# A recurrent attention and mixture-of-experts block: set-up without a barrier, and other PSUM banks for the last batch's late stage

## The edit

Loads wait on semaphores of their own, w1 and v1 land in `probs` instead of `hid`, and the meeting is gone: each consumer waits for what it reads. Memsets of q_st and k_st are done as 32-bit words, on VectorE and at GpSimd's start. The set-up's q, k and logits use ps_s. Phase constants, the split of v1, and the rows for W1 are made inside batch 0 (SET_AT), whose score units come later (UNIT_FIRST), and the ten warming products are left out in batch 0. In the last late stage the FFN uses the banks of ps_s; the products with w1g run chunk by chunk of the context into ps_u; and the sums over the context are made by columns of products in ps_y instead of additions on GpSimd.

```diff
+BF16_ONES = 1.0019378662109375
...
+        w1_in_sb = probs[:, 0, :, :].rearrange("p a n -> p (a n)")
+        v1_in_sb = probs[:, 1, 0:2, :].rearrange("p a n -> p (a n)")
...
+        def f_bank(b, n):
+            return d_bank[(n + 1) % 2] if b + 1 < B else ps_s[:, n % 2, :]
+
+        def y_bank(b, n):
+            return d_bank[(n + 1) % 2] if b + 1 < B else ps_s[:, 2 + n % 2, :]
+
+        def g_bank(b, t):
+            bank = d_bank[t // 2] if b + 1 < B else x_bank[t // 2]
+            return bank[:, t % 2 * G1:(t % 2 + 1) * G1]
...
+        PE_LAST = dict(back=0, on=1, att=4, yT=5, mag=5, lg=5, ph=6, f=(7, 8, 9, 11, 13, 14, 17, 19), y=(11, 12, 15, 16, 19, 21, 22, 23), stats=26, hidden=(26, 30), gT=(30, 30), mlp=32, cols=(21, 25, 25, 25), hid=(21, 23, 26, 29))
...
+        ACT_LAST = dict(gate=2, hT=0, yT=4, tg=5, turns=14, sqrt=7, relu=(6, 8, 8, 10, 11, 14, 17, 18), w=(12, 13, 14, 14, 15, 18), squares=20, mix=28, gelu=29, gT=(30, 31))
...
+        DVE_LAST = dict(sums=0, norm=0, x1=2, yn=3, split=3, sg=5, acc=4, phase=7, residue=9, rank=9, cw2=10, wgt=11, wc=12, mem_r=12, mem_i=16, recip=13, mem=17, rot_a=19, rot_b=26, share=(22, 22), var=26, ga=28, out=29)
...
+        POOL_LAST = dict(scale=3, xin=3, c0=4, sigmoid=5, c1=8, rot=19, sum01=22, sumsq=23, sum23=22, mixed=(14, 15, 16, 17, 18), var=23, ynb=24)
+        UNIT_FIRST = (7, 7, 7, 7, 8, 8, 8, 9, 9, 11, 12, 13, 14, 16, 18, 18, 18, 19, 20, 22, 24, 25, 26, 27, 28, 29, 30, 31, 31, 32, 33, 33)
+        SET_AT = dict(trig=6, v_hi=6, v_lo=9, scale=8, consts=17, rows=19, w1g=22, sin=7)
...
-            e.dma_start(hid[:, 0:4, :], w1.rearrange("p (a n) -> p a n", a=4)).then_inc(w_in, 16)
+            e.dma_start(w1_in_sb, w1).then_inc(w1_in, 16)
...
-            e.dma_start(hid[:, 4:6, :], v1.rearrange("p (a n) -> p a n", a=2)).then_inc(w_in, 16)
-            e.dma_start(w2_sb[:, :, :], w2.rearrange("p (c d) -> p c d", c=C0)).then_inc(v_in, 16)
-            e.dma_start(v2_sb[:, :, :], v2.rearrange("p (c d) -> p c d", c=E1)).then_inc(v_in, 16)
...
-            e.wait_ge(set_pool, 1)
+            e.dma_start(w2_sb[:, :, :], w2.rearrange("p (c d) -> p c d", c=C0)).then_inc(w2_in, 16)
+            e.dma_start(v1_in_sb, v1).then_inc(v1_in, 16)
+            e.dma_start(v2_sb[:, :, :], v2.rearrange("p (c d) -> p c d", c=E1)).then_inc(v2_in, 16)
+
+            e.wait_ge(q_zero, 1)
...
-            e.wait_ge(set_pool, 2)
+            e.wait_ge(k_ones, 1)
             for r in range(ROUNDS):
                 stack(0, r)
-            e.wait_ge(met, 4)
-            for n in go:
-                e.sem_inc(go[n], 1)
...
-        def meet(e, name):
-            e.drain().then_inc(met, 1)
-            e.wait_ge(go[name], 1)
...
-            nx = per_batch[0]
-            e.wait_ge(first_in, 16)
-            next_T(nx)
-            next_q(nx)
-            next_k(nx)
-            next_zT(nx)
-            next_logits(nx)
...
-            meet(e, "pe")
+            def head():
+
+                nx = per_batch[0]
+                e.wait_ge(first_in, 16)
+                e.wait_ge(w.nz_ok, nx.nz_ok + 1)
+                transposed(lambda t: z[:, t, :], into(ps_y), ident, w.nzT_ps)
+                e.wait_ge(w.nT_ok, nx.nT_ok + 1)
+                e.matmul(ps_s[:, 0, :], wq, nT[:, :], start=True, stop=True).then_inc(w.qkv_ps, 1)
+                e.wait_ge(w.nzs_ok, nx.nzs_ok + 1)
+                transposed(lambda t: zs[:, t, :], into(ps_m), ident, w.zT_ps)
+                e.matmul(ps_s[:, 1, :], wk, nT[:, :], start=True, stop=True).then_inc(w.qkv_ps, 1)
+                e.wait_ge(w.xT_ok, nx.xT_ok + 1)
+                logits(ps_s[:, 3, :], w.lg_ps)
+
+            def set_rows():
+
+                e.wait_ge(scaled, 1)
+                for c in range(CTX):
+                    i = e.matmul(ps_m[:, 0:G1], ones[:, :], w1g[:, c, :], start=c == 0, stop=c == CTX - 1)
+                for c in range(CTX):
+                    e.matmul(ps_y[:, 0:G1], fr[:, 0, c * P:(c + 1) * P], w1m[:, c, :], start=c == 0, stop=False)
+                e.matmul(ps_y[:, 0:G1], ones[0:1, :], rows_sb[:, 0:G1], start=False, stop=True)
+                i = e.matmul(ps_y[:, G1:G1 + D], ones[0:1, :], rows_sb[:, G1:G1 + D], start=True, stop=True)
+                i.then_inc(rows_ps, 1)
+
+            head()
+
+            def columns_of(s_, src, start, stop):
+
+                for t in range(NT):
+                    i = e.matmul(ps_y[:, 2 * t + s_:2 * t + s_ + 1], src[:, t * P:(t + 1) * P], mean_col[:, :],
+                                 start=start and t == 0, stop=stop and t == NT - 1)
+                return i
...
                             e.wait_ge(w.hi2_ok, d.hi2_ok + 1)
+                        if n == 0 and more:
                             e.wait_ge(w.tg_ok, d.tg_ok + 1)
-                        elif n == 1:
+                        elif n == 1 and more:
                             e.wait_ge(w.ph_ok, d.ph_ok + 1)
-                        elif n < 4:
+                        elif 2 <= n and (n < 4 or not more):
                             e.wait_ge(w.r_ok, d.r_ok + n - 1)
-                        else:
+                        elif n >= 4:
                             e.wait_ge(w.yc2_ok, d.yc2_ok + n - 3)
-                        f32r_product(d_bank[(n + 1) % 2], v1_hi, v1_lo, n, y_hi, y_lo,
+                        f32r_product(f_bank(b, n), v1_hi, v1_lo, n, y_hi, y_lo,
                                      w.lo2_ok if n == 0 else None, d.lo2_ok + 1, w.f_ps)
                     if kind == "y" and q == at["y"][n]:
                         e.wait_ge(w.a_ok, d.a_ok + n + 1)
-                        if n < 6:
+                        if n < 6 and more:
                             e.wait_ge(w.r_ok, d.r_ok + n + 3)
-                        else:
+                        elif n >= 2:
                             e.wait_ge(w.yc2_ok, d.yc2_ok + n - 1)
-                        bank = d_bank[(n + 1) % 2]
+                        bank = y_bank(b, n)
...
-                if q == at["stats"]:
+                for c in range(CTX):
+                    if not more and q == at["hid"][c]:
+                        if c < 2:
+                            e.wait_ge(w.c01_ok, d.c01_ok + c + 1)
+                        else:
+                            e.wait_ge(w.ri_ok, d.ri_ok + c - 1)
+                        for t in range(NT):
+                            i = e.matmul(g_bank(b, t), ctxt[:, c, t * P:(t + 1) * P], w1g[:, c, :],
+                                         start=c == 0 and t % 2 == 0, stop=c == CTX - 1 and t % 2 == 1)
+                            if c == CTX - 1 and t % 2:
+                                i.then_inc(w.g_ps, 1)
+                    if not more and q == at["cols"][c]:
+                        if c == 0:
+                            e.wait_ge(w.tg_ok, d.tg_ok + 1)
+                            e.wait_ge(w.c01_ok, d.c01_ok + 2)
+                            columns_of(0, ctxt[:, 0, :], True, False)
+                            columns_of(0, ctxt[:, 1, :], False, False)
+                        elif c == 1:
+                            e.wait_ge(w.sq_ok, d.sq_ok + 2)
+                            columns_of(1, squares[:, 0, :], False, False)
+                            columns_of(1, squares[:, 1, :], False, False)
+                        else:
+                            e.wait_ge(w.ri_ok, d.ri_ok + c - 1)
+                            i = columns_of(0, ctxt[:, c, :], False, c == 3)
+                            if c == 3:
+                                i.then_inc(w.st_ps, 1)
+                if more and q == at["stats"]:
...
                         e.wait_ge(w.hi_ok, of.hi_ok + loop + 1)
+                    if b == 0 and loop == 0 and c in (0, 4):
+                        e.wait_ge(w1_split, 2 if c else 1)
...
+                    if b == 0 and loop == 0 and ex == 0:
+                        e.wait_ge(w2_in, 16)
...
+                    if not b and q == SET_AT["consts"]:
+                        set_rows()
...
-                        for c in range(WARM):
+                        for c in range(WARM if b else 0):
...
-                        if UNIT_AT[n] == q:
+                        if (UNIT_AT if b else UNIT_FIRST)[n] == q:
...
+                        else:
+                            e.wait_ge(w1g_set, 1)
...
-            e.wait_ge(w_in, 32)
-            e.copy(w1_hi[:, :], hid[:, 0:4, :].rearrange("p a n -> p (a n)"))
-            e.copy(v1_hi[:, :], hid[:, 4:6, :].rearrange("p a n -> p (a n)")).then_inc(hi_set, 1)
-            e.wait_ge(set_up, 8)
-            a(sin_phi[:, :], ws[:, :], ACT.Sin)
-            a(cos_phi[:, :], ph_abs, ACT.Sin, bias=half_pi[:, :], scale=-1.0)
...
-            a(o_sb[:, 0:1], tiny[:, :], ACT.Silu)
-            meet(e, "act")
+            def head():
+
+                nx = per_batch[0]
+                e.wait_ge(set_up, 1)
+                a(o_sb[:, 0:1], tiny[:, :], ACT.Silu)
+                e.wait_ge(w.nzT_ps, nx.nzT_ps + 1)
```

(181 more changed lines are left out.)

27 lines of the change are left out of this document (removed).

## The program it belongs to

```python
xn = layernorm(x)
s = attention(xn)                    # 16 heads of 8 channels
g = silu(ffn0(xn))                   # 2 loops of: rmsnorm, top 2 of 4 groups, 1 of 2 experts in each, 256 hidden
x = x + s * g

xn = layernorm(x)
mag = sigmoid(xn @ W_mag.T + b_mag) * 5
phi = random_phases * position * 0.01
mem_r = cumsum(mag * xn * cos(phi)) / sqrt(cumsum(mag) + 1e-8)      # mem_i with sin
phi_q = phi + xn @ W_q.T + b_q                                      # rotates mem_r, mem_i to ret_r, ret_i
context = concat([xn * cos(phi), xn * sin(phi), ret_r, ret_i])      # 4 chunks of 128
h = gelu((layernorm(context) * ln_g + ln_b) @ W1.T + b1)
s = xn + h @ W2.T + b2
g = silu(ffn1(xn))                   # sigmoid router, top 2 of 8 experts, relu squared, 128 hidden
x = x + s * g
```

## The kernel as it stood

| What | us |
|---|---|
| median of 3 runs | 1270.76 |
| the profiled execution's own time | 1269.64 |
| its span in the profile | 1267.8 |
| TensorE busy | 1116.1 (88%) |
| VectorE busy | 868.5 (69%) |
| ScalarE busy | 772.1 (61%) |
| GpSimd busy | 417.8 (33%) |
| TensorE busy from 0 to 50 us | 16.25 |
| TensorE busy from 1240 to 1268 us | 15.57 |

### One profiled run, no edit

The page is one execution under the profiler, slowest core; times in us unless marked ns, Lnnn a source line. Parts: engine busy times, 40 slices in busy tenths (PEclk is TensorE's granted clock), DMA queues, the critical chain, the costliest instruction groups (busy, mean ns, idle before and its releaser), DMA issues. The chain is left out here.

```text
span 1267.8 us, 19084 instructions
## 1 busy us (share of the span) xinstructions
PE 1116.1 (88%) x6980; PEld 727.3 (57%) x6980; DVE 868.5 (69%) x1911; ACT 772.1 (61%) x1443; POOL 417.8 (33%) x352
## 2 busy tenths in 40 slices
PE   2689999899989999899999999899998999899775
PEld 1566457672667546673576636674476826675254
DVE  6557569855896658955697648966698657975272
ACT  2234767558654777558664686547774586647762
POOL 4022224431535115341335215251154314241043
PEclk9898999899999999999999999999999999999978
DMA  4100020001100020001100020000200011000000
GB/s 179 60 1 2 27 61 1 2 10 58 30 1 3 10 86 1 3 1 44 52 1 2 11 67 20 1 3 23 73 1 3 3 53 34 1 3 11 1 1 9
DMA packets 21572, 30.10 MB, mean 24 GB/s; under 512 B 2628, under 2 KB 17349, under 8 KB 21221
## 3 DMA queue, kind: packets, MB, share of 16 engines
q1 hardware_dynamic: 21480, 28.89, 7.1%
HBM read 20.07 MB, written 8.81 MB: 23 GB/s over the span
## 5 line engine op out<-in xcount | busy, mean ns | idle before, releaser
L1305 DVE TENSOR_REDUCE smax<-ps_s 128x2 f32<-128x1024 f32 x256 | 305.3, 1219 | 105.6 <-PE ps_s L587 104.3
L827 ACT ACTIVATE probs<-ps_s 128x1024 f32<-128x1024 f32 x256 | 244.5, 1024 | 46.5 <-PE ps_s L649 46.0
L571 PE MATMUL ps_u<-w_sb,hid 128*128 128x128 f32 x2048 | 249.8, 276 | 17.7 <-ACT hid L813 9.8
L571 PEld LDWEIGHTS ps_u<-w_sb,hid 128*128 128x128 f32 x2048 | 243.4, 192 | 37.3 <-ACT hid L813 19.8
L813 ACT ACTIVATE hid<-ps_u 128x512 f32<-128x512 f32 x256 | 151.6, 598 | 174.2 <-PE ps_u L414 173.4
L892 POOL TENSOR_TENSOR z<-z,part_y 128x512 f32<-128x512 f32 x96 | 125.1, 1303 | 224.9 <-ACT part_y L799 222.9
L799 ACT ACTIVATE part_y<-ps_u,cw 128x128 f32<-128x128 f32 x384 | 109.7, 370 | 89.7 <-PE ps_u L571 89.7
L662 PE MATMUL ps_u<-probs,v_aug 128*32 128x512 f32 x1024 | 136.4, 605 | 7.1 <-ACT probs L827 7.1
L410 PE MATMUL ps_u<-x_hi,w_hi 128*128 128x512 f32 x256 | 125.5, 490 | 14.3 <-SPq L348 8.3
L649 PE MATMUL ps_s<-q_st,k_st 64*128 64x512 bf16 x512 | 90.4, 385 | 24.2 <-ACT probs L827 22.0
L587 PE MATMUL ps_s<-k_st,q_st 64*128 64x512 bf16 x512 | 91.5, 394 | 15.3 <-DVE smax L1305 15.3
(11 more groups left out here) (262 smaller groups left out, 1866.0 us busy)
## 6 DMA issues: line engine op xcount, KB each, us to landing
scr_q<-work SPq DMA_DIRECT2D x8, 384.0 KB, 4.2
scr_k<-work SPq DMA_DIRECT2D x8, 384.0 KB, 2.5
q_st<-scr_q SPq DMA_DIRECT2D x32, 96.0 KB
k_st<-scr_k SPq DMA_DIRECT2D x32, 96.0 KB
x_next<-in_x SPq DMA_DIRECT2D x8, 256.0 KB, 2.8
q_st<-scr_q SPq DMA_DIRECT2D x32, 64.0 KB
k_st<-scr_k SPq DMA_DIRECT2D x32, 64.0 KB
out<-outb SPq DMA_DIRECT2D x8, 256.0 KB, 2.3
```

Source lines behind the costliest of these rows:

```text
L571: i = e.matmul(bank[:, t * P:(t + 1) * P], hid[:, m % RING, t * P:(t + 1) * P], w2_sb[:, m, :], start=c == 0, stop=c == 1)
L827: a(probs[:, v % 2, 2 * pair:2 * pair + 2, :], ps_s[:, 2 * pair:2 * pair + 2, :], ACT.Exp, scale=float(HD) ** -0.5).then_inc(w.p_ok, 1)
L1305: e.tensor_reduce(smax[:, t, first:first + 3:2], ps_s[:, bank:bank + 2, :], AX.X, ALU.max).then_inc(w.max_ok, 1)
```

## On the chip

The kernel now needs 2.5% less time.

The changed kernel takes 1237.95 us, the median of four runs (1236.69 to 1238.01), beside 1269.42 us for the kernel before, run with it (1266.62 to 1272.01). The ratio is 0.975, with a 95% interval of 0.9726 to 0.9774. The profiled execution took 1238.01 us with a span of 1235.9 us, so 31.9 us less span than before. The engines' busy times hardly changed: what went is time in which TensorE waited.

What follows compares the result with a forecast made beforehand. The prediction took the meeting alone to bound the kernel's head: 1271 us less 20 us in the head and 6 us in the tail gives 1245 us, range 1229 to 1257 us.

Steps and rivals of the forecast that it cites:

- 20 us in the head: Head: first product 31 us earlier, about 25 us left at point 9, constants inside batch 0 take some 5 us; 20 us kept.
- 6 us in the tail: Last late stage: GpSimd's sums (2.92 us) fall away, half of two product rows (5.62 and 3.62 us) stays behind; 6 us.
- the operands of the first products near 33 us: Head before the change: batch 0's products have operands near 33 us, yet the first starts at 48.26 us.
- The first product: Head of batch 0: without the meeting it waits only for its own operands and starts near 17 us, 31 us earlier.
- the first scores: Batch 0: they still need half of the gathers; scr_k near 18 us, those scores near 32 us.
- point 9: Batch 0: after seven score units are pushed into two points, about 25 us of the lead remain here.
- the scores' wait for the gathers: Batch 0: scores still need the gathers; 19.3 us passed from scr_k's issue to the first product, half the gathers suffice.
- the packed score units: Batch 0: seven score units are pushed into two points, so about 25 us of the lead remain at point 9.
- the constants made inside batch 0: Batch 0: rows on TensorE, scaling, sines and w1g, now made there, take some 5 us more.
- half of the products behind the last context chunk: Tail: of two rows of products (5.62 and 3.62 us), only half is left behind the last rotated context chunk.
- the FFN's other banks: Tail: ScalarE is nearly full until the squares, so little is expected from the decoupled banks.
- The forecast's way to a slower end: Batch 0: constants' stalls and packed scores keep TensorE at its lower clock, some 36 us; about 1276 us; slower 0.02.

## Afterwards

### Why the prediction was right in direction and range, and where its sizes were off

The forecast was 1245 us, from 20 us in the head and 6 us in the tail. Measured were 1237.95 us: 31.5 us by the medians. The head gave 10 us more than forecast. That the total missed by only 7 us is in part luck: the tail gave 1.5 us less, and 2.6 us were lost in the batches between, which no term held.

**The main cause is the meeting.** Before, no FFN product of batch 0 could start until the queue had issued its last gather and let all engines go, at 48.26 us. With the meeting put back alone the changed kernel took 1256.2 us, 18.3 us more, its first product again waited for the queue, until 38.61 us, and batch 0's first exponential started 19.8 us later. The rest of the head's gain, 10.2 us at that exponential, remains with the meeting in place: it is mainly the earlier preparation, as 9.65 us of it stand at the first product. Part of that is the normalised tile, 4.08 us beside a memset of GpSimd that ran from 6.61 to 10.12 us, and 1.11 us without. (The prediction put the operands of the first products near 33 us; VectorE was done with w_lo, which the second of them reads, only at 37.93 us.) The Trainium skill, SBUF — State Buffer, Who interferes with whom, says that a VectorE operation in a two-port mode and a GpSimd operation exclude each other for the whole instruction; the 4.08 us against 1.11 us agree, though no row shows the mode.

**The estimates up to chunk 9 of batch 0's first loop held in size, but not in all their reasons.** The first product was put near 17 us and came at 14.47 us; the first scores were put near 32 us and came at 34.77 us; of the lead 25 us were to remain at point 9, and at hidden chunk 9 27.1 us did. The forecast named two losses on the way, the scores' wait for the gathers and the packed score units. The trace has no wait for the gathers: the first scores ran right behind the products ahead of them. The packed units are there, as 3.2 us in which TensorE waited for row maxima of VectorE. Two losses were not forecast: 3.0 us in which TensorE waited for ScalarE, which waited for the router weights, and behind that the clock, 0.50 of 2.4 GHz in the windows from 27 to 30 us. In a run with constants left out that come later, the clock did not fall there, and it was 1.7 us ahead.

**The step that failed: the constants made inside batch 0 were charged 5 us.** The runs show no such cost: with most of them left out (the products for the rows, the scalings, w1g) the first exponential of batch 0 started at 104.49 us instead of 104.53 us. That run's lead of 1.7 us by its clock, before the first constant that it left out, was unchanged behind the scalings; it lost the lead only behind the pause between the loops, where it ran at 1.2 GHz from 60 to 72 us without the products. The sines stayed in it; in the changed kernel they ended at 37.14 us, ahead of a wait of 1.79 us of ScalarE for TensorE. TensorE's products for the rows (58.70 to 63.27 us) lie in the pause between the two loops, in which it waits for VectorE and GpSimd and in which ten warming products of 4.14 us had run before. And that pause became shorter: the row maximum of one score unit no longer stands ahead of VectorE's shares. With that unit put back by one point the second loop started at 71.39 us instead of 69.33 us. So the head gave 30.0 us by batch 0's exponentials and not 20 us: 2.1 us more at chunk 9, 5 us not lost to constants, and 2.9 us more from there on, of which the unit's move is 2.1 us. Counting added operations at about their duration was the error; the stretch in which they run decides.

**The tail was over-sized: 4.5 us, not 6 us.** With the old late stage put back alone the kernel took 1241.93 us, 4.0 us more. That half of the products behind the last context chunk is left was right, but the term took them at the old durations. TensorE's granted clock fell to 1.2 GHz at 1218 us, and the 16 products took 6.74 us. At 2.4 GHz they took 3.70 us. This was so with eight products of 256 columns moved between the one-column products ahead, where the kernel took 1233.54 us; and also, in one execution, with the meeting put back and the order as it was. There the tail took 62.9 us from the last copy of attention sums to the end, 9.1 us less than before, so the term's size hung on the clock. What makes it fall is not shown. A second, smaller loss: the gate's activation now comes behind the copy of hT, with a table load of 1.28 us ahead of it, and the gated tile x starts 5.39 us behind the last copy of sums instead of 4.61 us. That ScalarE would keep the FFN's other banks from paying held: the squares start 42.5 us behind that copy, and 42.1 us before.

**Not foreseen: 2.6 us went in the batches between.** Of these 1.24 us lie in batch 1, in the pause between its loops, behind which TensorE stayed at 1.2 GHz for longer. I took ScalarE's exposed table load at the start of batch 1 for the cause; with the load hidden again the batch still took 148.06 us, so that fell. In the one execution with batch 0 ended 2.1 us later (a score unit put back by one point) the batch took 146.92 us, as before. That fits the moment at which the clock falls and rises, but which condition sets that moment was not tried. The rest, about 1.3 us, is spread over later batches and stays open.

**The slower side did not occur.** The forecast's way to a slower end needed TensorE at its lower clock through batch 0. Its price was read wrongly: an expert of 16 products takes 1.95 us at 2.4 GHz (1.1 us is 8 products), and one took 3.21 us at 1.2 GHz, so the 16 experts would have cost some 20 us and not 14 us. The granted clock from the first product to the second loop's router was 0.97 of 2.4 GHz, and it had been 0.92 from 48.26 to 87.80 us before, where the first products came cold out of the meeting.

### What to carry to other kernels

A barrier at the head costs every engine the slowest preparation; give each consumer a wait for what it reads and let the constants of later stages fill pauses of the first one. Before charging an added operation, look for a pause of its engine that something else ends: there it may cost nothing, as here. And look at the granted clock of a closing row of products before you size it: the same 16 products took 6.74 us or 3.70 us here. When a run with something left out starts a later stage at the same time, compare the steps between as well: here two shifts of the clock balanced.

### What the runs showed of the hardware

- TensorE's granted clock fell from 2.4 to 1.2 GHz at 1218 us, though its busy share was full in every 2 us window from 1206 us on. Ahead of the fall stood 32 products of one column each, 16 from 1214.99 us and 16 from 1216.69 us. With 8 products of 256 columns between such rows of 16 it did not fall, and the same 16 products behind took 3.70 us instead of 6.74 us. But the 32 did not bring the fall by themselves: with the meeting put back they ran in the same order at 1.00, and the 16 products took 3.70 us too; with ScalarE's wait moved, again in the same order, they took 5.39 us. In the changed kernel the clock had already been down once, 0.62 and 0.53 in the windows from 1204 to 1208 us, behind TensorE's waits; with the meeting put back it had not; with the products moved it had, and it did not fall again. What decides is open. The windows show the clock at 1.00 or 0.50 with mixtures only where it changed; the Trainium skill, TensorE: Matmul & The Clock Gate, Part 1: The HAM clock gate, says that there are just these two states, 2.4 and 1.2 GHz, and the trace agrees.
- A second wait on an activation that needs a new table put the table load behind the wait for its operand. In the changed kernel the load ran from 141.36 us, behind TensorE's product, and the activation at 142.66 us right behind it; with the wait elsewhere the load ran at 139.23 us, right behind the last exponential:

```profile
141.36 1.28 ACT L896 ACT_TABLE_LOAD   x1 [2.10 <-PE ps_u L420]
...
142.66 0.60 ACT L896 ACTIVATE hid<-ps_u 128x512 f32<-128x512 f32 x1
```

- With batch 0 ended 2 us later, batch 1 took 146.92 us instead of 148.16 us, with the same instructions in it. Differences of a microsecond between kernels are not to be read from one execution.
